# A Mamba-style language-model block: token rows gathered by indirect DMA, y gated time-major, the norm on ScalarE, a new plan of lags

**Profile.** How to read it: one execution, slowest core, us unless ns; L and a number is a source line. 1 busy time by engine, 2 the same in 40 slices (tenths; PEclk the granted TensorE clock), 3 DMA queues, 4 the chain that set the end, 5 groups by cost and what they waited for, 6 DMA issues and landing times.

```text
span 2668.1 us, 37533 instructions
## 1 busy us (share of the span) xinstructions
PE 2303.5 (86%) x12264; PEld 1647.2 (62%) x12264; DVE 2333.1 (87%) x2079; ACT 1667.5 (62%) x4387; POOL 1642.4 (62%) x1482
## 2 busy tenths in 40 slices
PE   4899988756798988989898989898889898989899
PEld 1566665544575666666565757575757575757566
DVE  4888988799999999999999999999999999999950
ACT  1666776555676766666665657575757575767542
POOL 0000000176697878778878877887878696878742
PEclk9899998856799999999999999999999999999999
DMA  3233323402020202021111111120202020202000
GB/s 112 86 98 110 98 87 123 150 22 81 16 82 24 89 25 81 33 73 47 59 48 58 60 46 65 41 87 27 89 20 85 21 85 25 81 24 82 24 3 14
DMA packets 78937, 165.68 MB, mean 62 GB/s; under 512 B 7334, under 2 KB 42790, under 8 KB 78270
## 3 DMA queue, kind: packets, MB, share of 16 engines
q1 hardware_dynamic: 56894, 138.07, 15.7%
q10 hardware_dynamic: 21888, 25.69, 2.8%
HBM read 120.66 MB, written 42.47 MB: 61 GB/s over the span
## 4 chain that ended last, share of the span: by engine, by line
PE 35%; DVE 31%; POOL 17%; issue 10%; ACT 6%; DMA 0%; DVEq 0%; SPq 0%; POOLq 0%; ACTq 0%
DVE psum L1128 20%; POOL work L565 11%; PE psum L623 9%; PE psum L719 6%; PE psum L755 5%; PE psum L707 4%; DVE work L1135 4%; PE psum L725 3%; ACT psum L956 3%; PE psum L638 3%; PE psum L645 2%; POOL work L548 2%; POOL work L551 2%; DVE work L1108 2%; PE psum L612 1%
## 5 line engine op out<-in xcount | busy, mean ns | idle before, releaser
L565 POOL TENSOR_TENSOR work<-work 128x1024 f32<-128x1024 f32 x512 | 1210.8, 2367 | 67.1 <-DVE psum L1128 66.6
L1128 DVE TENSOR_TENSOR_SCAN psum<-psum,work 128x1024 f32<-128x1024 f32 x512 | 1172.8, 2291 | 88.4 <-ACT psum L956 72.7
L956 ACT ACTIVATE psum<-work,a_neg 128x255 f32<-128x255 f32 x2048 | 845.8, 458 | 0.1
L755 PE MATMUL psum<-ident,work 128*128 128x128 f32 x4096 | 593.3, 292 | 273.2 <-DVE work L1135 242.3
L755 PEld LDWEIGHTS psum<-ident,work 128*128 128x128 f32 x4096 | 483.3, 149 | 500.1 <-DVE work L1135 316.4
L1135 DVE TENSOR_TENSOR work<-psum,work 128x1024 f32<-128x1024 f32 x512 | 627.2, 1225 | 57.2 <-DVE psum L1128 2.8
L719 PE MATMUL psum<-work,ffw 128*128 128x256 f32 x2816 | 653.4, 380 | 0.0
L719 PEld LDWEIGHTS psum<-work,ffw 128*128 128x128 f32 x2816 | 516.9, 191 | 66.7 <-issue 8.0
L532 POOL TENSOR_TENSOR work<-work 128x512 f32<-128x512 f32 x64 | 81.4, 1272 | 507.1 <-DMA work<-chan 506.9
L725 PE MATMUL psum<-ffw,work 128*128 128x512 f32 x704 | 334.3, 609 | 0.0
L875 ACT ACTIVATE state<-psum 128x4 f32<-128x4 f32 x448 | 76.3, 170 | 342.3 <-DVE work L1135 341.9
(11 more groups left out here) (105 smaller groups left out, 1747.7 us busy)
## 6 DMA issues: line engine op xcount, KB each, us to landing
work<-bc SPq DMA_DIRECT2D x128, 512.0 KB, 3.8
work<-chan SPq DMA_DIRECT2D x64, 512.0 KB, 3.4
chan<-work ACTq DMA_DIRECT2D x16, 1024.0 KB, 5.9
chan<-work SPq DMA_DIRECT2D x16, 1024.0 KB, 6.7
work<-widx SPq DMA_DIRECT2D x33, 256.0 KB, 2.6
out<-work ACTq DMA_DIRECT2D x32, 256.0 KB, 2.0
work<-in_wT SPq DMA_DIRECT2D x1, 4096.0 KB, 13.5
work<-ids_a SPq DMA_DIRECT2D x9, 257.5 KB, 7.9
```

The costliest lines, as they stand in the source:

```text
L565: ins = nc.gpsimd.tensor_tensor(dbu[at % ND], dtu[pair % 2][:, e % 2, :].rearrange("p (a t) -> p a t", a=1).broadcast_to([P, QN, TB]), b_r ...
L755: mm = nc.tensor.matmul(p_yt[:, e % 2, b2, :], hc[at % NG][:, i, P * b2:P * b2 + P], ident[:], is_transpose=True, start=(q % QP == 0 and i ...
L956: nc.scalar.activation(hq[at % 2][:, i, 1:TB], tiles[pair % 2][:, e % 2, 0, 1:TB], ACT.Exp, scale=a_neg[:, n:n + 1]).then_inc(da_ready, 1)
L1128: nc.vector.tensor_tensor_scan(h, h, dbu[at % ND].rearrange("p i t -> p (i t)"), 0.0, ALU.mult, ALU.add).then_inc(scanned, 1)
```

**Timings so far.**

- time, median of 3 runs: 2670.25 us (2669.63 to 2676.09)
- the profiled execution: its time, its span: 2669.9 us, 2668.1 us
- busy, share of the span: TensorE, VectorE, ScalarE, GpSimd: 86%, 87%, 62%, 62%
- 1020 to 1150 us (a chunk with a carried state), busy of 130 us: TensorE, VectorE, ScalarE, GpSimd: 116.30, 121.70, 88.03, 105.78 us
- the same, TensorE's granted clock: 0.99 of full speed
- 0 to 540 us (set-up and stage A), busy: TensorE, VectorE: 436.06, 436.06 us
- last product with C, end of the span: 2567.7 us, 2668.1 us

**Computes.**

```python
h = softmax(table, axis=1)[x]                       # (2, 2048, 512)
# h = h + mixer(layernorm(h))
xn = rms_norm(layernorm(h)) * norm_w
x_inner, z = split(xn @ in_proj_w.T)                # 1024 + 1024
xc = silu(causal_conv4(x_inner) + conv_b)
B, C, dt = split(xc @ x_proj_w.T)                   # 16, 16, 1
dt = softplus(dt * dt_w + dt_b)
# for each time t, 1024 channels x 16 states:
#   s = exp(dt * A) * s + (dt * u) * B ;  y = sum_n(s * C) + D * u     (u = xc)
y = y * silu(z)
h = h + y @ out_proj_w.T + layernorm(h)             # residual: h and its layernorm
# h = h + ffn(layernorm(h)), weights drawn from a 16-entry table
g, up = xn2 @ gate.T, xn2 @ up.T                    # 512 -> 1376
h = h + (silu(g) * up) @ down.T
```

**Patch.** silu(z) rows and residual rows are stored once to HBM, for each id, and gathered for the tokens by indirect DMAs issued from GpSimd: silu(z) into a time-major tile, once a chunk, the residual added by the DMA to the output projection's copy. So the one-hots of the scan part, the matmuls "sz" and the four residual matmuls of "op" go. VectorE multiplies the time-major sums, straight out of PSUM, with silu(z) ("fin"); TensorE transposes the product back and ScalarE copies it ("ygc"). The norm moves from VectorE to ScalarE as scale and bias; the kept copy of h2 goes, since h2 is double-buffered and is the output tile too. There are three `hc` buffers for two, two `th` for one, the steps of VectorE stand between scan and product, and the plan is one list over all slots with new lags.

```diff
-NG = 2
+NG = 3
-SHARE = 2.93
-FIRST_FREE = [-3, -1, -2]
-GU0 = 15
+SHARE = 2.9
+TAIL_SHARE = 3.9
+GAP = 8
...
 def plan():
-    pe, act, dve, pool = ({s: [] for s in range(QUADS)} for _ in range(4))
...
+    pe, act, dve, pool = Plan(), Plan(), Plan(), Plan()
+    small = {}
+    for c in range(NB):
+        for p in range(PAIRS):
+            s = QUADS * c + QP * p
+            pe.put(s + QP, "yb", c, p)
+            dve.put(s + QP, "fin", c, p)
+            act.put(s + QP + 2, "ygc", c, p)
+            d = s + (3 if s else 2)
+            act.put(d, "du", c, p)
+            pe.put(d, "du", c, p)
+            small[s + QP] = small.get(s + QP, 0) + 0.55
+            small[d] = small.get(d, 0) + 0.55
+        pool.put(QUADS * c + (3 if c else 0), "szg", c, 0)
+
+    pieces = []
+    for k in range(1, TURNS):
+        if k - 1 < NB:
+            pieces += [("op", k - 1, tb, n) for tb in range(TBB) for n in range(ET)]
+        if k > 1:
+            pieces += [("dn", k - 2, tb, n) for tb in range(TBB) for n in range(OT)]
+        if k - 1 < NB:
+            pieces += [("gu", k - 1, o, n) for o in range(OT) for n in range(4)]
+    last, room, at, first = {}, 0.0, 0, {}
+    while pieces:
+        name, c, n, piece = pieces[0]
+        room += (SHARE if at < QUADS * NB else TAIL_SHARE) - small.get(at, 0)
+        while pieces and room > 0:
+            name, c, n, piece = pieces[0]
+            if name == "op" and at < QUADS * (c + 1):
+                break
+            if name == "gu" and n == 0 and piece == 0 and at < last["op", c, TBB - 1] + GAP:
+                break
+            pieces.pop(0)
+            pe.put(at, name, c, n, piece)
+            last[name, c, n] = at
             room -= 1
         room = min(room, 0.5)
+        at += 1
+    for (name, c, n), s in last.items():
+        if name == "op":
+            act.put(s + 3, "h2", c, n)
+            pool.put(s + 5, "res", c, n)
+            dve.put(s + 5, "stats", c, n)
+            pool.put(s + 8, "rstd", c, n)
+            act.put(s + 8, "norm", c, n)
+            pe.put(s + 6, "xt", c, n)
+            act.put(s + 9, "xnT", c, n)
+        elif name == "dn":
+            dve.put(s + 2, "out", c, n)
+            act.put(s + 5, "store", c, n)
         else:
+            act.put(s + 3, "tanh", c, n)
+            pool.put(s + 5, "mid", c, n)
...
 # SyncE, set-up: the rows of each id to HBM
+            for t, r in VT:
+                sp.dma_start(token_r[P * t:P * t + r, :], full[0:r, t, CB:CB + DM]).then_inc(token_stored, 16)
+                sp.dma_start(token_z[P * t:P * t + r, :], full[0:r, t, CZ:CZ + DI]).then_inc(token_stored, 16)
...
 # GpSimd
             def rstd(c, tb):
                 pool.wait_ge(stats_ready, TBB * c + tb + 1)
+                nc.gpsimd.tensor_tensor(moments[tb][:, 1:2], moments[tb][:, 1:2], eps_e[:, :], ALU.pow
+                                        ).then_inc(rstd_part, 1)
+                pool.wait_ge(rstd_part, TBB * c + tb + 1)
+                nc.gpsimd.tensor_tensor(moments[tb][:, 2:3], moments[tb][:, 0:1], moments[tb][:, 1:2], ALU.mult
                                         ).then_inc(rstd_ready, 1)
+            def gather_silu_z(c):
+                if c == 0:
+                    pool.wait_ge(token_stored, 64)
+                    pool.wait_ge(token_loaded, 16)
+                else:
+                    pool.wait_ge(yts_ready, PAIRS * c)
+                for tb in range(TBB):
+                    at = TBB * c + tb
+                    nc.gpsimd.indirect_dma_start(
+                        silu_z[:, tb, :], None, token_z, bass.IndirectOffsetOnAxis(ap=token[:, at:at + 1], axis=0)
+                        ).then_inc(silu_z_loaded, 16)
+            def add_residual(c, tb):
+                pool.wait_ge(h2_copied, TBB * c + tb + 1)
+                at = TBB * c + tb
+                nc.gpsimd.indirect_dma_start(
+                    h2[c % 2][:, tb, :], None, token_r, bass.IndirectOffsetOnAxis(ap=token[:, at:at + 1], axis=0),
+                    compute_op=ALU.add).then_inc(h2_ready[tb], 16)
...
 # TensorE, "op"
-                    if piece == 0:
-                        for m in range(4):
-                            oh = ohb[:, 0, tt] if m < 3 else ohb[0:3 * V1, 1, tt]
-                            w = part[:, m, CB:CB + DM] if m < 3 else pack[0:3 * V1, CB:CB + DM]
-                            nc.tensor.matmul(bank, oh, w, start=(m == 0), stop=False)
-                    mm = nc.tensor.matmul(bank, yg[:, e, tt], outw[:, e, :], start=False, stop=(e == ET - 1))
+                    mm = nc.tensor.matmul(bank, yg[:, e, tt], outw[:, e, :], start=(e == 0), stop=(e == ET - 1))
-                elif name == "sz":
...
 # ScalarE
                 if name == "h2":
                     act.wait_ge(filled, FILLED["op", c, n])
+                    if c > 1:
+                        act.wait_ge(out_stored[n], 16 * (c - 1))
+                    nc.scalar.activation(h2[c % 2][:, n, :], shared[BANK["op", c, n]], ACT.Copy).then_inc(h2_copied, 1)
+                elif name == "norm":
+                    act.wait_ge(rstd_ready, TBB * c + n + 1)
                     if c > 0:
+                        act.wait_ge(filled, FILLED["xt", c - 1, n])
+                    nc.scalar.activation(xn2[n], h2[c % 2][:, n, :], ACT.Identity, scale=moments[n][:, 1:2],
+                                         bias=moments[n][:, 2:3]).then_inc(xn2_ready, 1)
-                elif name == "yT":
-                    act.wait_ge(hc_used, QUADS * c + QP * (n + 1))
-                    nc.scalar.activation(yts, p_yt.rearrange("p e b d -> p (e b d)").rearrange(
-                        "p (e t) -> p e t", e=2), ACT.Copy).then_inc(yts_ready, 1)
-                elif name == "szc":
+                elif name == "ygc":
+                    act.wait_ge(filled, FILLED["yb", c, n])
                     nc.scalar.activation(yg[:, 2 * n:2 * n + 2, :].rearrange("p e t -> p (e t)"),
-                                         shared[BANK["sz", c, n]], ACT.Copy).then_inc(silu_z_ready, 1)
+                                         shared[BANK["yb", c, n]], ACT.Copy).then_inc(yg_ready, 1)
-                elif name == "keep":
...
 # VectorE, set-up: only x_inner is split into bf16 parts
-                for lo, hi, dst in ((0, CX, part), (CX, CT, xpart)):
+                for lo, hi, dst in ((CX, CT, xpart),):
...
 # VectorE, steps
                 if name == "stats":
-                    dve.wait_ge(h2_ready, TBB * c + n + 1)
-                    nc.vector.bn_stats(st2[:, n, 0:6], h2[:, n, :]).then_inc(bn_part, 1)
+                    dve.wait_ge(h2_ready[n], 16 * (c + 1))
+                    nc.vector.bn_stats(ln[:, 0:6], h2[c % 2][:, n, :]).then_inc(bn_part, 1)
...
+                    nc.vector.tensor_scalar(moments[n][:, 0:1], moments[n][:, 0:1], -1.0, None, ALU.mult
                                             ).then_inc(stats_ready, 1)
-                elif name == "norm":
-                elif name == "onehot":
                 elif name == "out":
                     dve.wait_ge(filled, FILLED["dn", c, n])
+                    rows_out = h2[c % 2][:, n, :]
+                    nc.vector.tensor_tensor(rows_out, rows_out, shared[BANK["dn", c, n]], ALU.add
                                             ).then_inc(osb_ready, 1)
                 elif name == "fin":
+                    dve.wait_ge(hc_used, QUADS * c + QP * (n + 1))
+                    dve.wait_ge(silu_z_loaded, 16 * TBB * (c + 1))
+                    z = silu_z[:, :, 2 * P * n:2 * P * (n + 1)].rearrange("p b (e d) -> p e b d", e=2)
+                    nc.vector.tensor_tensor(yts.rearrange("p e (b d) -> p e b d", b=TBB), p_yt, z, ALU.mult
+                                            ).then_inc(yts_ready, 1)
...
+            for at in range(SLOTS):
+                if at < QUADS * NB:
+                    scan(at)
+                for name, c, n, piece in jobs(DVE_PLAN, at):
+                    step(name, c, n)
+                if at < QUADS * NB:
+                    times_c(at)
```

More of the change, by code:

```diff
@@ L73, in quad, with put @@
     return 2 * (q // QP) + q % 2, (q % QP) // 2
+class Plan(dict):
+    def put(self, at, name, c, n, piece=0):
+        self.setdefault(at, []).append((name, c, n, piece))
 def plan():
-    pe, act, dve, pool = ({s: [] for s in range(QUADS)} for _ in range(4))
[L93 to L119, removed]
+    pe, act, dve, pool = Plan(), Plan(), Plan(), Plan()
[12 more added lines that the diff above has]
+        pool.put(QUADS * c + (3 if c else 0), "szg", c, 0)
@@ L120, in plan @@
             room -= 1
         room = min(room, 0.5)
[L122 to L135, removed]
@@ L148 @@
 PARTS = {"op": ET, "dn": OT, "gu": 4}
[L149 to L172, removed]
+SLOTS = max(max(p) for p in (PE_PLAN, ACT_PLAN, DVE_PLAN, POOL_PLAN)) + 1
@@ L175, in when, with jobs @@
+def jobs(plan, at):
+    return plan.get(at, ())
 def when(plan, name):
-    return {(c, n): QUADS * k + q for k in range(TURNS) for q in range(QUADS)
```

(127 more changed lines are left out.)

81 lines of the change are left out of this document (32 added, 49 removed).

**Estimate beforehand.** The prediction took VectorE to set the pace in the scan part and TensorE at the end: 2670 less 80 (16 chunks), 6 (set-up) and 5 (end) gives 2579, about 2580 us, range 2540 to 2640.

**After the run.** The edit saved 6.3% of the run time.

The change brings the kernel from 2672.69 us to 2504.34 us (medians of four; 2503.91 to 2506.29), a ratio of 0.937 with a 95% interval of 0.9358 to 0.9382. The forecast was 2580 us, with 2540 as the low end: the direction was right, and the gain that it named, some 90 us, is a little over half of the 168 us that came.

The account below looks back on a forecast made before the run.

Parts of the forecast that it names:

- a net 4.9 us a chunk: Scan part: 3.9 us of VectorE's work and 2 us of its wait go, 1 us set against; 80 us in 16 chunks.
- VectorE sets the pace, so that its own work comes back: Scan part: VectorE sets the chunk; one-hots and norm leave it, two one-column steps come, some 3.9 us a chunk go.
- About half of the scans' wait for ScalarE goes: Scan part: about half of the scan's 4.9 us a chunk wait for ScalarE's decays was to go, 2 us a chunk.
- 1 us a chunk against it: Scan part: a loss of 1 us for gathers landing late and for the gating, which must wait for TensorE's sums.
- Set-up 6 us: Set-up: splitting 1536 columns for two tiles goes, about 11 us of VectorE, of which 6 us were counted.
- 5 us behind the last product: End of the kernel, with TensorE the chain: four left-over gate pieces and two residual groups go, 5 us.
- The rival, GpSimd filled up by the gathers: Scan part: gathers of 8 us or more make GpSimd set the chunk, about 2710 us; chance of slower 0.14.

**Why the forecast had the direction and half of the size.**

The main cause: VectorE's scans set the length of a chunk, and the change took 10.5 us a chunk from VectorE, 4.8 of it busy time and 5.6 idle time (128.0 to 117.5 us; 119.2 busy and 8.8 idle before, 114.4 and 3.2 after). Putting the parts back into the changed kernel, one by one, measured what each was worth: VectorE's one-hot comparisons and norm 57.0 us, two of ScalarE's lags (the slots by which a step stands behind the work that it waits for) with GpSimd's behind them 48.5, TensorE's one-hot matmuls 31.9, VectorE's order of steps 20.2, the third product buffer nothing; all at once 150.0 of the 168 us.

The forecast was a net 4.9 us a chunk (rounded to 5). Of the 5.6 us beyond it, 3.1 are the scans' waits, 1.0 the gap ahead of the product, 0.9 busy time and 0.6 a loss that was set too high.

- *VectorE sets the pace, so that its own work comes back.* Right in the main. The forecast had 3.9 us a chunk (62 us); the removed steps, put back as dead work, cost 57.0 us, and the scans waited for nothing in that run. They do not come back in full, as they last 5.2 us a chunk and cost 3.6.
- *About half of the scans' wait for ScalarE goes, 2 us a chunk, since ScalarE loses two copies, gains the norm and waits one slot later for TensorE.* This is the step that failed. The whole wait went: 58.5 us in twelve chunks before, none after. The forecast named the later slot but did not price it by ScalarE's own waits. ScalarE was not short of time: it was busy 84.5 us a chunk before (66%) and 83.3 after, so its own work hardly fell. It stood in its queue, in order, behind TensorE: 71.5, 70.1 and 67.0 us in twelve chunks, at the copy of the output projection, the tanh and the skip term, together 17 us a chunk; after, ScalarE waited 1 us a chunk for TensorE. With the first two of these steps back at two slots behind TensorE, and GpSimd's product of gate and up at three for five, the kernel took 2552.9 us, those two waits came back (52.2 and 84.1 us in 1300), and the scans waited 16.2 us for ScalarE. With the two steps alone moved it took 2532.0 us, and the scans waited 20.4 us for ScalarE. So 27.7 of the 48.5 us are ScalarE behind TensorE, and 20.9 more came with GpSimd nearer to the tanh. The lags are thus shown to be a cause of the wait, not the only one: with every part put back that was tried, the scans waited 3.1 of the old 4.9 us a chunk for ScalarE.
- *TensorE's lighter load* had no term in the scan part's sum, and no reason was given for that. TensorE is not the limit on average, but at the start of a chunk of the old kernel (1031.8 to 1048.8 us) it worked 17 us without a break, with ScalarE and then the scan waiting for the end of it. With discarded matmuls in place of the one-hots the kernel took 31.9 us more. The scans did not wait for the decays then (0.6 us in 1300), but 10.1 us for GpSimd, and VectorE's statistics 12.8 us for the gathered residual (0 and 4.2 us without these matmuls). Both stand behind ScalarE's steps: the gather is issued after its copy of the output projection, and GpSimd waited 41.1 us for its tanh step, for 21.8.
- *VectorE's steps between scan and product* did not occur in the sum. Before, the product idled 0.113 us each behind its scan; a step in between fills that gap and overlaps its scan. With the steps put back behind the product the kernel took 20.2 us more; put back beside the other parts, 34.6.
- *1 us a chunk against it, for gathers that land late and for the gating's wait for TensorE.* Too much: VectorE waited 4.2 us for the gathered residual and 0.3 us for the sums in eleven chunks, 0.4 us a chunk.
- *Set-up 6 us.* 4.7 us up to the first scan. The first two gathers, which GpSimd issues between its first and second scan input, then made the second scan wait 1.4 us.
- *5 us behind the last product.* 0.2 us. The four gate pieces and two residual groups (3.45 and twice 0.87 us) did go. But the last gating and its transposes are now ahead of the output projection: that began 3.6 us after the last product, where the old kernel had put its first residual matmuls there after 1.1 us. And its 32 matmuls took 15.63 us, for 13.75 in the old kernel (2.58 + 2.58 + 1.72 + 6.87). TensorE had just waited 2.4 us for the last product and 0.9 us for the gating; its granted clock was 1.00 of 2.4 GHz over 2380 to 2402 us, 0.58 over 2402 to 2406 (a mean of its two levels, mostly the lower, 1.2 GHz), 0.71 over 2406 to 2412 and 1.00 again over 2412 to 2422. The like stretch of the old kernel had 1.00.
- *The rival, GpSimd filled up by the gathers (8 us or more each, a chunk of about 130 us).* The gathers lasted 0.95 to 1.06 us each for silu(z) and about 1.6 us for the residual, some 5 us a chunk. GpSimd was 92% busy after (1194.4 of 1300 us), and the scans waited for it in none of the eleven chunks. The rival's own sum was off too: 105.8 of 130 us are 104 us a chunk, and four gathers of 8 us would have made it 136.

Left open are some 14 us: 18.6 us lie between the kernel with all these parts put back (2654.3 us) and the old one measured beside it (2673.0), and about 4 of them are the set-up. Two parts that no run put back bear on them. One is the skip term's place, one slot behind the transposes in the old plan and three in the new, where ScalarE had waited 67.0 us in twelve chunks. The other is the copy of the sums by ScalarE, on which TensorE waited 25.6 us in twelve chunks, 2.6 us of it right ahead of the 17 us without a break. Which of them it is, is not shown.

**What to carry to other kernels.**

Where an engine is the pace-setter, list the waits that end on it, and for each engine that it waits for, ask whether that one is short of time or stands in order behind a third. Here ScalarE was 66% busy and its own work stayed what it was: one slot more between two of its steps and TensorE, and two more for the GpSimd step behind them, were worth 48.5 us. An engine that is not the limit on average can still be it for 17 us at the start of a chunk, so lighten or spread its work where its waiters stand. On the pace-setter itself, an independent step between an instruction and the one that needs its result cost less here than the same step behind both (20.2 us in all).

**What the runs showed of the hardware that was not expected.**

- VectorE's one-hots and norm (tensor_scalar, operand in SBUF) had no fixed price. The comparison of 128 x 256 integers took 1435 ns on average in the old kernel, 1751 between scan and product, and 717 behind the product; the subtract-and-multiply of 128 x 512 took 681 ns in the old kernel, 809 between and 1528 behind, and the gating out of PSUM 673 to 680 ns in all. In the kernel with all the tried parts put back, these steps among them behind the product:

```profile
L1119 DVE TENSOR_SCALAR work<-work,small 128x512 f32<-128x512 f32 x20 | 30.6, 1528 | 0.0
L1130 DVE TENSOR_TENSOR work<-psum,work 128x512 f32<-128x512 f32 x40 | 27.2, 680 | 0.0
...
L1113 DVE TENSOR_SCALAR work<-ffw,ident 128x256 bf16<-128x256 int32 x20 | 13.6, 717 | 0.0
```

  In the old kernel's trace a single comparison took from 340 to 2523 ns. One pair began at 1060.57 us, 0.16 us after a GpSimd product (1060.41 us, 2.35 us long), and took 2.61 us; a subtract-and-multiply at 1066.63 us, with GpSimd idle, took 0.54 us.

  The Trainium skill, "SBUF — State Buffer", section "Who interferes with whom", says that a VectorE instruction in a two-port mode, which tensor_scalar can enter, and GpSimd shut each other out for a whole instruction, the first to issue winning, while one with a single SBUF input outside these modes is left alone. The rows agree: the tensor_scalar's mean varies by 2.4 and 2.2 times from place to place and run to run, that of the multiplication out of PSUM hardly at all, and the times of the single steps above fit. No run took GpSimd away.

- An indirect gather of 128 rows landed 4.8 to 5.1 us after its issue (median 5.0) when it added 256 KB (the residual), and after 4.9 us in the median for 512 KB (silu(z)). The Trainium skill, "DMA: Bandwidth & Descriptors", section "Anatomy of one DMA — SWDGE (gpsimd) path", fits 2.0 us plus the bytes at 436 GB/s; by that an estimate is 2.6 and 3.2 us. The measured times are longer by 2.4 and 1.7 us (medians, counted from the start of GpSimd's instruction, which itself lasts 1.6 and 1.0 us), so here the measurement decides: a gather lands more than a slot of 3.7 us after its issue, and a step that reads it has to come that much later. The two lines are of one tile's view each, the residual and silu(z):

```profile
DMA to landing us min/median/max: 4.8/5.0/5.1
```

```profile
DMA to landing us min/median/max: 4.2/4.9/6.7
```
